# A graph-attention layer: the eight products of a unit in runs of 3, 3 and 2, and the output projection in the fourth place

### Which function is being tuned?

```python
h = jnp.maximum(_layernorm(x, axis=-1), 0.0)
q = (h @ Wq + bq).reshape(b, n, H, HD)     # k and v alike
scores = jnp.einsum('bqhd,bkhd->bhqk', q, k) / jnp.sqrt(jnp.float32(HD))
scores = scores + (1.0 - adj)[None, None, :, :] * -1000000000.0
attn = jax.nn.softmax(scores, axis=-1)
out = jnp.einsum('bhqk,bkhd->bqhd', attn, v).reshape(b, n, d)
x = x + out @ Wo + bo
```

### What does the change do?

Before, TensorE's order in a period is: transpose, two scores, transpose, `weigh` of two key tiles, and in one period of four `project_out` ahead of `weigh`. After, it is: transpose, then either `weigh` or `project_out`, then transpose, then two scores. The four periods of a unit hold `weigh` of 3 key tiles, of 3, of 2, and `project_out`. A tile's transpose comes 5 tiles behind its score instead of 4, and the other engines' steps for a tile come up to one tile later. The number of buffers (`QBUFS`, 5) and all instructions' shapes stay.

```diff
@@ -462,7 +462,7 @@
     step(count - 1, 0)
 
 
-LAG = 4
+LAG = 5
 QBUFS = 5
 
 
@@ -476,13 +476,13 @@
     q_hh, q_ll, k_hl, qk_loaded = early
     B, N, D, T, PAIRS, HD = sh.B, sh.N, sh.D, sh.T, sh.PAIRS, sh.HD
     UT = 8
-    QK_AT = {0: (0, 1), 1: (2,), 2: (3, 4), 4: (5, 6), 5: (7,)}
-    V_AT, Y_AT, X_AT = 3, 6, 7
-    OUT_STEP = 4
+    QK_AT = {0: (0, 1), 1: (2,), 2: (3, 4), 3: (5,), 4: (6, 7)}
+    V_AT, Y_AT, X_AT = 4, 5, 6
+    OUT_STEP = 3
     US = 2 * PAIRS
     BT = UT * US
-    OUT_AT = {52: (0, 0), 60: (0, 1), 4: (1, 2), 12: (1, 3), 20: (1, 4), 28: (1, 5), 36: (1, 6), 44: (1, 7)}
-    WEIGH_AT = {4: (0, 1), 6: (2, 3), 8: (4, 5), 10: (6, 7)}
+    OUT_AT = {51: (0, 0), 59: (0, 1), 3: (1, 2), 11: (1, 3), 19: (1, 4), 27: (1, 5), 35: (1, 6), 43: (1, 7)}
+    WEIGH_AT = {6: (0, 1, 2), 8: (3, 4, 5), 10: (6, 7)}
     TAKE_BACK, TAKE_AT = divmod(max(WEIGH_AT) + 1 + UT, UT)
     with ExitStack() as ctx:
         def sb(name, shape, dt):
@@ -610,12 +610,13 @@
 
             def batch(b, first, last):
                 for k in range(BT):
-                    if not first or k >= 1:
-                        norm(b, k - 1)
+                    if not first or k >= 2:
+                        norm(b, k - 2)
                     for back, t in outs(k, first):
                         add_bo(b - back, t)
 
             def flush(b):
+                norm(b, -2)
                 norm(b, -1)
                 for t in range(2, T):
                     add_bo(b - 1, t)
@@ -651,11 +652,14 @@
                     for j in (k, k + 1):
                         if not first or j >= LAG:
                             keep_half(b, j - LAG)
-                        exp(b, j - 1)
+                        if not first or j >= 2:
+                            exp(b, j - 2)
 
             def flush(b):
-                o_high(b, -2)
+                exp(b, -1)
                 for k in range(1 - LAG, 0):
+                    if k == -1:
+                        o_high(b, -2)
                     keep_half(b, k)
                 o_high(b, -1)
 
@@ -703,17 +707,21 @@
                         o_low(b, k // UT - TAKE_BACK)
                     for back, t in outs(k, first, 1):
                         add_y(b - back, t)
-                    take_low(b, k)
                     if not first or k >= 1:
-                        invert(b, k - 1)
+                        take_low(b, k - 1)
+                    if not first or k >= 2:
+                        invert(b, k - 2)
 
             def flush(b):
+                keep_half(b, -LAG)
+                take_low(b, -1)
+                invert(b, -2)
                 invert(b, -1)
-                for k in range(-LAG, 0):
+                for k in range(1 - LAG, 0):
                     keep_half(b, k)
-                    if k + LAG < 2:
-                        add_y(b - 1, k + LAG + 2)
-                    if k == 1 - LAG:
+                    if k > -3:
+                        add_y(b - 1, k + 4)
+                    if k == -1:
                         o_low(b, -2)
                 o_low(b, -1)
                 for t in range(4, T):
@@ -781,27 +789,27 @@
             def batch(b, first, last):
                 if first:
                     score(b, 0, first)
-                for k in range(BT):
+                for k in range(1, BT, 2):
                     if not first or k >= LAG:
                         turn(b, k - LAG)
-                    if k % 2 == 1:
-                        score(b, k, first)
-                        if not (last and k == BT - 1):
-                            score(b, k + 1, first)
                     for back, t in outs(k, first):
                         project_out(b - back, t)
-                    for back, step in ((2, k % UT + UT), (1, k % UT)):
-                        if step in WEIGH_AT and (not first or k >= back * UT):
-                            weigh(b, k // UT - back, WEIGH_AT[step])
+                    for back, step in ((2, (k + 1) % UT + UT), (1, (k + 1) % UT)):
+                        if step in WEIGH_AT and (not first or k + 1 >= back * UT):
+                            weigh(b, (k + 1) // UT - back, WEIGH_AT[step])
+                    if not first or k + 1 >= LAG:
+                        turn(b, k + 1 - LAG)
+                    score(b, k, first)
+                    if not (last and k == BT - 1):
+                        score(b, k + 1, first)
 
             def flush(b):
-                late = [WEIGH_AT[step] for step in WEIGH_AT if step >= UT]
-                for k in range(-LAG, 0):
+                for k in (1 - LAG, 3 - LAG):
                     turn(b, k)
-                    if k + LAG < 2:
-                        project_out(b - 1, k + LAG + 2)
-                    if k + LAG < len(late):
-                        weigh(b, -2, late[k + LAG])
+                    if k + LAG + 9 in WEIGH_AT:
+                        weigh(b, -2, WEIGH_AT[k + LAG + 9])
+                    turn(b, k + 1)
+                    project_out(b - 1, (k + LAG + 3) // 2)
                 for step in WEIGH_AT:
                     weigh(b, -1, WEIGH_AT[step])
                 for t in range(4, T):
```

### What does the profiler show before the change?

The page is one execution under the profiler, slowest core; times in us unless marked ns, Lnnn a source line. Parts: engine busy times, 40 slices in busy tenths (PEclk is TensorE's granted clock), DMA queues, the critical chain, the costliest instruction groups (busy, mean ns, idle before and its releaser), DMA issues.

```text
span 3819.0 us, 85989 instructions
## 1 busy us (share of the span) xinstructions
PE 3774.8 (99%) x33280; PEld 2578.2 (68%) x33280; DVE 2538.1 (66%) x5124; ACT 2166.6 (57%) x3607; POOL 1313.2 (34%) x1158
## 2 busy tenths in 40 slices
PE   7999999999999999999999999999999999999998
PEld 6888888888876666666666666666666666666665
DVE  5344433443438777777777777777777777777775
ACT  3232232222317766667666676666766767667674
POOL 0000000000005445444454444544445444454443
PEclk9999999999999999999999999999999999999999
DMA  6544545445455555555555555555555555555552
GB/s 237 194 184 162 199 179 183 184 170 192 187 171 155 152 149 160 148 155 156 148 160 148 155 156 148 161 147 155 155 149 160 147 156 155 149 159 148 155 155 87
DMA packets 295023, 617.84 MB, mean 162 GB/s; under 512 B 29201, under 2 KB 61969, under 8 KB 294673
## 3 DMA queue, kind: packets, MB, share of 16 engines
q1 hardware_dynamic: 294672, 613.01, 53.2%
HBM read 411.57 MB, written 201.33 MB: 160 GB/s over the span
## 4 chain that ended last, share of the span: by engine, by line
PE 70%; DVE 0%; DMA 0%; issue 0%; ACT 0%; DVEq 0%; SPq 0%
PE o_ps L765 25%; PE s_ps L736 19%; PE t_ps L750 15%; PE y_ps L777 10%; DMA k_hl<-qk_scratch 0%; DVE probs L672 0%; DVE pT L683 0%; DVE xy L696 0%; ACT probs L630 0%; DVE oT_lo L690 0%; ACT oT_hi L645 0%; DVE low L672 0%; DVE recip L678 0%; DVEq L60 0%; SPq L60 0%
## 5 line engine op out<-in xcount | busy, mean ns | idle before, releaser
L604 POOL TENSOR_SCALAR probs<-probs,recip 128x1024 f32<-128x1024 f32 x1024 | 1154.6, 1128 | 2473.0 <-DVE recip L678 2473.0
L672 DVE CUSTOM_DVE_ANT_0 probs<-s_ps,mask 128x1024 f32<-128x1024 f32 x1024 | 1245.9, 1217 | 60.2 <-PE s_ps L736 60.1
L630 ACT ACTIVATE probs<-probs,low 128x1024 f32<-128x1024 f32 x1024 | 1182.6, 1155 | 2.0 <-DVE low L672 1.9
L636 ACT COPY pT<-t_ps 128x512 f32<-128x512 f32 x1024 | 602.2, 588 | 779.6 <-PE t_ps L750 769.6
L683 DVE COPY pT<-t_ps 128x512 f32<-128x512 f32 x1024 | 697.8, 681 | 513.1 <-PE t_ps L750 494.4
L765 PE MATMUL o_ps<-pT,v_sb 128*64 128x512 f32 x4096 | 992.8, 606 | 0.9 <-DVE pT L683 0.9
L750 PEld LDWEIGHTS t_ps<-ident,probs 64*128 64x128 f32 x16384 | 631.7, 138 | 489.1 <-issue 419.2
L750 PE MATMUL t_ps<-ident,probs 64*128 64x64 f32 x16384 | 701.4, 225 | 5.8 <-DVE pT L683 4.5
L736 PE MATMUL s_ps<-k_hl,q_hh 64*128 64x512 f32 x4096 | 684.7, 412 | 6.1 <-PEq L94 4.2
L765 PEld LDWEIGHTS o_ps<-pT,v_sb 128*64 128x64 f32 x4096 | 249.5, 136 | 365.6 <-issue 339.6
L363 DVE SCALAR_TENSOR_TENSOR lo_out<-qk_ps,bqk,hi_out 128x1024 fp32r<-128x1024 f32 x128 | 164.3, 1284 | 434.7 <-ACT hi_out L274 434.7
(11 more groups left out here) (60 smaller groups left out, 3867.3 us busy)
## 6 DMA issues: line engine op xcount, KB each, us to landing
k_hl<-qk_scratch SPq DMA_DIRECT2D x512, 256.0 KB, 4.5
qk_scratch<-hi_out SPq DMA_DIRECT2D x128, 512.0 KB, 2.6
qk_scratch<-lo_out SPq DMA_DIRECT2D x128, 512.0 KB, 2.6
q_hh<-qk_scratch SPq DMA_DIRECT2D x256, 256.0 KB, 4.0
q_ll<-qk_scratch SPq DMA_DIRECT2D x256, 256.0 KB, 4.2
v_sb<-v_scratch SPq DMA_DIRECT2D x128, 512.0 KB, 4.2
v_scratch<-v_out SPq DMA_DIRECT2D x64, 512.0 KB, 2.9
xy<-in_x SPq DMA_DIRECT2D x128, 256.0 KB, 2.6
```

The source lines that it names most:

```text
L604: nc.gpsimd.tensor_scalar(probs[:, j, :], probs[:, j, :], recip[:, j:j + 1], 1.0, ALU.mult, ALU.mult).then_inc(normed, 1)
L630: nc.scalar.activation(probs[:, j, :], probs[:, j, :], ACT.Exp, bias=low[:, j:j + 1], scale=-1.0, accum_out=total[:, j:j + 1]).then_inc(ex ...
L636: nc.scalar.copy(pT[:, slot, hd, :, (2 * qt + 1) * HD:(2 * qt + 2) * HD], t_ps[1][:, :].rearrange("p (t n) -> p t n", t=T)).then_inc(kept[ ...
L672: nc.vector.tensor_tensor_reduce(probs[:, j, :], s_ps[k % 2][:, :], mask[:, qt, :], 1.0, 3.0e38, ALU.add, ALU.min, low[:, j:j + 1]).then_i ...
```

### How long did it take before?

| | us |
|---|---|
| time, median of 3 runs | 3818.89 (3817.6 to 3819.69) |
| time of the profiled execution | 3820.75 |
| span of the profiled execution | 3819.0 |
| TensorE matmuls busy | 3774.8 (99% of the span) |
| VectorE busy | 2538.1 (66%) |
| ScalarE busy | 2166.6 (57%) |
| GpSimd busy | 1313.2 (34%) |
| chain that ended last, `weigh` (L765) | 25% |
| chain that ended last, `score` (L736) | 19% |
| chain that ended last, `turn` (L750) | 15% |
| chain that ended last, `project_out` (L777) | 10% |

### What was expected?

TensorE, busy for all 2300 us examined, was taken to bound the attention stage. Saving 128 x 0.16 = 20 us, less perhaps 2 us for the longer lag at the start, gave 3801 us, range 3795 to 3810 us.

### What happened to the run time?

About level: a run takes 0.31% less time than it did.

The changed kernel takes 3807.2 us (median of 7 runs, 3805.44 to 3809.11) against 3819.01 us for the kernel before (median of 7, 3817.6 to 3819.69): a ratio of 0.9969, with a 95% interval of 0.9958 to 0.9981, or 11.8 us less. The profiled execution of the changed kernel took 3809.11 us, with a span of 3807.3 us; the span before was 3819.0 us, so the two traces differ by 11.7 us, as the medians do.

What follows compares the result with a forecast made beforehand.

Steps and rivals of the forecast that it cites:

- TensorE alone bounds the attention stage: Attention stage: TensorE busy 2300 of 2300 us, no other engine above 79%; only shortening its sequence pays, making it wait costs.
- Main cause: TensorE's weighing: one run less per unit saves its entry and exit, 0.16 us, in each of 128 units: 20 us.
- The sum: Gain over all units: 128 x 0.16 = 20 us, with perhaps 2 us taken back at the stage's start.
- The projection's switch to a transpose: On TensorE behind the projection: assumed to cost as much as its switch to weighing, with 2.94 us up to the weighing.
- TensorE should not wait: Attention stage in the new order: waits of TensorE for other engines should not appear.
- the longer lag at the start: Start of the attention stage: the longer lag takes back perhaps 2 us of the gain.
- the range: Forecast time of the whole kernel: 3795 to 3810 us around 3801 us.
- A transpose's copy has 0.56 us to spare: Tightest link, a copy due before the next transpose with only two scores between: some 0.56 us spare, kept by the new order.
- the way to a slower time that the prediction named: VectorE, masking two tiles plus extra copies, reaches that copy late: 0.35 us waiting per unit, about 3844 us; slower: chance 0.06.

Runs made afterwards that it cites:

- the kernel with the places filled: Changed kernel with the first batch's first four units weighed in four runs of 2 key tiles, their `o_ps` taken out one tile later: 3800.0 us, ratio 0.9951 to the kernel before.

### Why was the prediction right, and where its size was off?

- *TensorE alone bounds the attention stage, so only its own sequence counts.* Right. Between 1300 and 3690 us the traces show TensorE waiting for no other engine, before or after. Its busy time over the whole span fell by 17.5 us with the same matmuls.
- *Main cause: one run of weighing less per unit saves 0.16 us.* Right, and shown. Before, the eight key tiles of a unit were weighed in four runs of 2, 1.87 us each; now in runs of 3, 3 and 2, of 2.72 us for a run of 3. A run pays about 0.15 us whatever its length. The unit fell from 20.75 to 20.61 us; over the 121 units between the first projection and the last in the same rhythm the two traces differ by 17.4 us (2511.15 against 2493.79 us), 0.143 us per unit. With the grouping alone put into the old kernel, lag and order untouched, the unit also took 20.61 us and the kernel 3809.3 us. With one run of the changed kernel cut in two by a transpose, the unit rose by 0.28 us and the kernel to 3843.2 us; 0.15 us of the 0.28 are the second run's price, and 0.13 us the transpose's way into it. The sum had 128 x 0.16 = 20 us for all units; at 0.143 us it is 18 us.
- *The projection's switch to a transpose costs what its switch to a run did.* Right: 2.94 us in both traces.
- *TensorE should not wait, and the longer lag at the start takes back perhaps 2 us.* This is the step that was off, in its size and its reason. The steady part got no waits, but the first batch did. The argument gave the projection a place of its own in TensorE's order and left out that in the first units no projection is due. There two transposes follow each other with nothing between, and TensorE waits 1.04 us for the copies of the first, then 0.18 us for a mask. Such a unit took 19.22 us, from its first run of weighing to the next unit's, where the kernel before took 17.81 us, 5.6 us in four units. Over the whole span TensorE's idle time grew by 5.8 us instead of 2, and its busy time fell by 17.5 us instead of 20: so 11.7 us between the two traces (11.8 by the medians) and not 18. The time lies within the range because the range was wider than this loss, not because the loss was foreseen. That the lag costs anything is not shown: the grouping alone, with lag 4, took 3809.3 us and has waits of 1.33 us in the same places. With the first four units weighed in four runs of 2, the waits there vanished, these units took 17.81 us again and the kernel 3800.0 us; the four units account for 5.6 us of those 7.2, the rest is not settled.
- *A transpose's copy has 0.56 us to spare, and the new order keeps that gap.* It held for the scores between two transposes, but that is not the tightest place any more. In the period after the projection VectorE now waits 1.08 us for GpSimd, which it did not before, adds the output and masks a tile before it copies: the copy then starts at 2419.48 and lasts 0.67 us, and the next transpose starts at 2420.44, 0.29 us after its end. With both runs of 3 cut to 2 and 1 by the next transpose, TensorE waited 0.65 us per unit for this copy (70.9 us in 109 units), and the kernel took 3965.1 us. So the way to a slower time that the prediction named, VectorE late with a copy, was real, but at another copy than the one it watched: the one that a run of weighing covers. The run of 3 key tiles in this period covers it with 0.29 us left, and that was not foreseen.

### What carries over to other kernels?

Where one engine is busy all the time, count its switches between kinds of work, not only its work: read from start to start, a block of one kind can have a price that does not depend on its length (here 0.15 us beside 0.86 us per key tile), and merging blocks saves it once per merge. Then walk through the start and the end of the loop with the new schedule: a place that holds only work that is not yet due is empty there, and whatever it used to hide comes into view. And check the period whose cover became shorter, with the copies of other engines in it, since the order of one engine's work can be safe in three periods of four.

### What did the runs show of the hardware?

A run of `weigh` took 1.01, 1.87 and 2.72 us for 1, 2 and 3 key tiles: about 0.15 us and then 0.86 us per tile. The weight loads show a place where the price may lie. The timeline of all engines of the changed kernel, PEld being the weight loads:

```profile
2401.60 0.75 PEld L758 LDWEIGHTS t_ps<-ident,probs 64*128 64x128 f32 x16
2401.83 0.67 PE L758 MATMUL t_ps<-ident,probs 64*128 64x64 f32 x16
...
2404.19 0.14 PEld L773 LDWEIGHTS o_ps<-pT,v_sb 128*64 128x64 f32 x2 [0.28 <-issue]
2405.15 0.58 PEld L758 LDWEIGHTS t_ps<-ident,probs 64*128 64x128 f32 x16 [0.81 <-issue]
2405.15 0.72 PE L758 MATMUL t_ps<-ident,probs 64*128 64x64 f32 x16
```

After scores, which use tiles of 64 rows as the transposes do (64*128 in their rows), the first loads of a transpose start 0.23 us ahead of its matmuls (2401.60 and 2401.83). After a run of `weigh`, which uses 128 rows (128*64), they start only with them (2405.15), and the load unit had stood idle for 0.81 us. The Trainium skill says in "TensorEngine Tiling (Array Packing)", Key Properties, that a change of the tiling mode drains TensorE; the trace agrees with that, with 0.15 us for a run whatever its length, though no run here tells a drain from the late load.

In the first microseconds of the attention stage the granted clock was not at its full level. From 1155 to 1162 us it was 0.51 in the changed kernel, close to the lower of its two levels (1.2 GHz), behind a wait of 1.44 us for a load of keys, and 16 transposes took 1.05 us there against 0.66 us later. In all five traces with such a wait (1.2 to 1.6 us) the clock of this stretch was between 0.51 and 0.65; in the one without it, that of the kernel with the places filled, it was 1.00. That the wait alone brings the lower clock is not shown, since the stage begins with several other waits.
